# Type weights made by TensorE, and half of the look-ups issued inside the second layer of a graph network

## The diff under test

1. The type weights come from TensorE: `comp` is laid out as a block-diagonal tile, transposed, and multiplied with `basis` in eight products near the start; ScalarE takes them out, SyncE stores them to `wr_d` and reads them back as `Wr`. Their place moves to a part of `XD`, which ScalarE clears afterwards. Their transposes and products with `gat_w` move from group 14 to group 2 of layer 0, and all gathers from group 12 on wait for it.
2. Only the look-ups of groups 0 to 11 stand ahead of layer 1; those of group 12 + g are issued behind the gather of group g.
3. The dense steps are dealt out anew: 13 fewer at the type weights, 6 more between layers 0 and 1, 9 more in layer 1, 4 fewer in layer 2, 2 more in the scores.
4. The node scores of the attention move into the source-score stage, in three parts. The reciprocal of the softmax sum is now spread to the edges ahead of the final loop (a backward scan with a carry through TensorE).
5. In the final loop TensorE sums in PSUM what VectorE summed before: weighted edges plus own share, and then the sums plus the residual. VectorE takes the statistics, and ScalarE the normalised rows, from PSUM.

```diff
-        tail = G[:, 4 * HALF * D:]
-        bass_, WW, cmpb = places(tail, P, [NB * D, 2 * R * D, R * NB])
-        Wr, WrT = WW[:, 0:R * D], WW[:, R * D:2 * R * D]
+
+
+        PART = 4
+        IP = P // PART
+        LATE = 4 * (HALF - 3)
+        RELW, BT_cols = XD[:, LATE * D:(LATE + 2 * R) * D], XD[:, (LATE + 2 * R) * D:(LATE + 2 * R + IP) * D]
+        Wr, WrT = RELW[:, 0:R * D], RELW[:, R * D:2 * R * D]
+        BT = BT_cols[0:PART * NB, :]
+        SR_f, CT_f, CB_f = places(G[:, 4 * HALF * D:], P, [IP * D, PART * R, PART * NB])
+        SR, CT, CB = SR_f[0:PART * R, :], CT_f[0:PART * NB, :], CB_f[0:PART * R, :]
+        LATE_END = LATE + 2 * R + IP
...
-                    if l == 0 and s == HALF - 1:
+                    if l == 0 and s == 2:
...
-        DENSE = {0: lambda s: 2 if s < HALF - 1 else 1, "relations": 14, "between": 2, 1: lambda s: 1, 2: lambda s: int(s % 3 != 0)}
+        DENSE = {0: lambda s: 2 if s < HALF - 1 else 1, "relations": 1, "between": (0, 8, 2), 1: lambda s: 1 + int(s % 3 == 0), 2: lambda s: int(s % 2 != 0)}
...
-            (cut(bass_, D), basis.rearrange("b i o -> i b o")),
-            (cmpb, bcast(comp.rearrange("r b -> (r b)"))),
...
+            sp.wait_ge(parts_taken, 9)
+            sp.dma_start(wr_d, SR).then_inc(parts_stored, 16)
+            sp.wait_ge(parts_stored, 16)
+            for j in range(PART):
+                sp.dma_start(cut(Wr[j * IP:(j + 1) * IP, :], D), wr_d[j * R:(j + 1) * R, :].rearrange("r (i o) -> i r o", o=D)
+                             ).then_inc(parts_moved, 16)
...
-            for g in range(HALF - 3, HALF):
-                first_gathers(g)
-            g_.wait_ge(relation_done, 2)
-            for g in range(HALF, NG[0]):
+            g_.wait_ge(relation_done, 3)
+            for g in range(HALF - 3, NG[0]):
...
-            for t in range(T):
+            EARLY = 12
+            for t in range(GRP[1][EARLY][0]):
                 look_up(t)
-            g_.wait_ge(slots_found, T * 16)
+            g_.wait_ge(slots_found, GRP[1][EARLY][0] * 16)
 
             g_.wait_ge(rows_taken, FIRST[1])
             g_.wait_ge(table_stored, NG[0] * 16)
             for g in range(NG[1]):
+                if g >= EARLY:
+                    g_.wait_ge(slots_found, sum(GRP[1][g]) * 16)
                 gather("h", g, h_d, slot_i, g3, slot_bound)
+                if EARLY + g < NG[1]:
+                    t0, w = GRP[1][EARLY + g]
+                    for t in range(t0, t0 + w):
+                        look_up(t)
...
+            pe.wait_ge(bases_loaded, 2 * PART * 16)
+            nc.tensor.transpose(BK[4][0:PART * NB, 0:PART * R], CB, ident[0:PART * R, 0:PART * R]).then_inc(bases_combined, 1)
+            pe.wait_ge(parts_taken, 1)
+            for q in range(8):
+                if q >= 4:
+                    pe.wait_ge(parts_taken, q - 2)
+                nc.tensor.matmul(BK[1 + q % 4][0:PART * R, :], CT, BT[:, q * 512:(q + 1) * 512], start=True, stop=True).then_inc(bases_combined, 1)
+            pe.wait_ge(parts_taken, 9)
...
-                    pe.wait_ge(relation_terms, 2 * NB - 1)
+                    pe.wait_ge(parts_moved, PART * 16)
...
+                if kind == "scores" and s == 2:
+
+                    pe.wait_ge(attention_dve, 1)
+                    pe.wait_ge(back_taken, FIRST[3])
+                    for k in range(2):
+                        for h in range(H):
+                            last = nc.tensor.transpose(BK[k][0:T, h * P:(h + 1) * P], VAL[:, (k * H + h) * T:(k * H + h + 1) * T], ident[:, :])
+                    nc.tensor.transpose(BK[3][0:T, 0:P], repm[:, :], ident[:, :])
+                    nc.tensor.transpose(BK[3][0:T, P:P + T], mk_in[:, :], ident[0:T, 0:T])
+                    nc.tensor.transpose(BK[3][0:T, P + T:P + 2 * T], mk_out[:, :], ident[0:T, 0:T]).then_inc(node_parts, 1)
+                if kind == "scores" and s == 4:
+                    pe.wait_ge(node_ends, 1)
+                    nc.tensor.matmul(BK[2][0:T, 0:2 * H], mk_out[:, :], CE[:, :], start=True, stop=True).then_inc(node_parts, 1)
...
+            for g in range(-2, NG[3]):
+                if g + 2 < NG[3]:
+                    n, t0, w, c = group(3, g + 2)
+                    pe.wait_ge(weighted, g + 3)
+                    if g >= 0:
+                        pe.wait_ge(sums_ready, n - 1)
+                    for t in range(w):
+                        o = slice(t * P, (t + 1) * P)
+                        nc.tensor.matmul(BK[g % 2][:, o], XT[g % 2][:, o], ident[:, :], start=True, stop=False)
+                        last = nc.tensor.matmul(BK[g % 2][:, o], HT[g % 2][:, o], ident[:, :], start=False, stop=True)
+                    last.then_inc(weightedT, 1)
                 if 0 <= g + 1 < NG[3]:
                     n, t0, w, c = group(3, g + 1)
+                    k = (g + 1) % 2
                     if g >= 1:
+                        pe.wait_ge(final_rows, g)
+                    nc.tensor.matmul(BK[2 + k][:, 0:c], ident[:, :], XD[:, t0 * D:t0 * D + c], start=True, stop=False)
+                    pe.wait_ge(sums_ready, n + 1)
                     for t in range(w):
+                        o = slice(t * P, (t + 1) * P)
+                        last = nc.tensor.matmul(BK[2 + k][:, o], SUM[n % 2][:, o], ident[:, :], start=False, stop=(t == w - 1))
                     last.then_inc(sums_back, 1)
...
+            for j in range(PART):
+                act.dma_start(CB[j * R:(j + 1) * R, j * NB:(j + 1) * NB], comp).then_inc(bases_loaded, 16)
+                act.dma_start(cut(BT[j * NB:(j + 1) * NB, :], D), basis[:, j * IP:(j + 1) * IP, :]).then_inc(bases_loaded, 16)
...
+            for q in range(8):
+                act.wait_ge(bases_combined, q + 2)
+                nc.scalar.copy(SR[:, q * 512:(q + 1) * 512], BK[1 + q % 4][0:PART * R, :]).then_inc(parts_taken, 1)
...
+                    nc.scalar.activation(XD[:, LATE * D:LATE_END * D], ident[:, 0:1].broadcast_to([P, (LATE_END - LATE) * D]),
+                                         ACT.Copy, scale=0.0).then_inc(relation_done, 1)
...
-                        a = OT[(g - 1) % 4][:, t * D:(t + 1) * D]
-                        last = nc.scalar.activation(a, a, ACT.Identity, bias=nb[:, i + t:i + t + 1], scale=rs[:, i + t:i + t + 1])
...
-            def relation_term(b):
-                term = cut(Wr if b == 0 else WrT, D)
-                cmp3 = cmpb.rearrange("p (r b) -> p r b", b=NB)
-                nc.vector.tensor_tensor(term, bc_mid(bass_[:, b * D:(b + 1) * D], R), bc_in(cmp3[:, :, b], D),
-                                        ALU.mult).then_inc(relation_terms, 1)
-                v.wait_ge(relation_terms, max(2 * b, 1))
-                if b:
-                    nc.vector.tensor_tensor(Wr, Wr, WrT, ALU.add).then_inc(relation_terms, 1)
-                    v.wait_ge(relation_terms, 2 * b + 1)
...
+            def node_scores(part):
+
+
+                own_score, node_score = VAL[:, H * T:2 * H * T], VAL[:, 0:H * T]
+                if part == 0:
+                    v.wait_ge(back_taken, FIRST[3])
...
-                    if l == 0 and s < HALF - 1:
-                        for b in islice(terms, 2):
-                            relation_term(b)
...
+                    if s in (1, 3, 5):
+                        node_scores((s - 1) // 2)
...
+            link(nc.vector.tensor_tensor(cut(FM, P), cut(FM, P), bc_mid(repT, H), ALU.mult))
+            nc.vector.tensor_tensor(SF, SF, FM, ALU.mult)
+            for h in range(H):
+                o = slice(h * P, (h + 1) * P)
+                last = nc.vector.tensor_tensor_scan(BM[:, o][:, ::-1], fn[:, ::-1], FM[:, o][:, ::-1], 0.0, ALU.mult, ALU.add)
+            link(last)
+            nc.vector.tensor_copy(CE[:, 0:H], cut(BM, P)[:, :, 0]).then_inc(attention_dve, 1)
+            v.wait_ge(attention_pe, 4)
+            link(nc.vector.tensor_copy(CO[:, 0:H], BK[7][0:T, 0:H]))
+            for h in range(H):
+                o = BM[:, h * P:(h + 1) * P]
+                last = nc.vector.scalar_tensor_tensor(out=o, in0=lf[:, :], scalar=CO[:, h:h + 1], in1=o, op0=ALU.mult, op1=ALU.add)
+            link(last)
+            nc.vector.tensor_tensor(AL, AL, BM, ALU.mult).then_inc(attention_dve, 1)
...
+                    v.wait_ge(finals_loaded[g % 2], ((g + 2) // 2 + 1) * 16)
+                    nc.vector.tensor_tensor(heads(HT[g % 2][:, 0:c]), heads(XDT[g % 2][:, 0:c]), by_head(ESR, t0, w), ALU.mult
+                                            ).then_inc(weighted, 1)
...
-                    i, o, tl = g % 2 * 4, OT[g % 4][:, 0:c], HT[g % 2][:, 0:c]
-                    v.wait_ge(attention_act, 4)
+                    i = g % 2 * 4
                     v.wait_ge(sums_back, g + 1)
-                    if g >= 4:
-                        v.wait_ge(scattered[g % 4], sum(GRP[3][k][1] for k in range(g % 4, g, 4)) * 16)
-                    nc.vector.tensor_tensor(heads(o), heads(BK[2 + g % 2][:, 0:c]), by_head(RD, t0, w), ALU.mult)
```

(122 more changed lines are left out.)

40 lines of the change are left out of this document (13 added, 27 removed).

## The program it belongs to

```python
N = 50000; E = 12500; D = 128; R = 8; HEADS = 4; NUM_BASES = 20
# first network: embedding, then two layers
h = node_feat @ W_emb + b_emb
for l in range(2):
    W = einsum('rb,bdf->rdf', w_coe[l], bases[l])          # 4 bases
    msg = einsum('nd,rdf->rnf', h, W)[etype, src] * norm
    h = relu(batchnorm(segment_sum(msg, dst) + h @ self_loop[l]))
x = layernorm(x + h)
# second network: mean by type, then attention
W = einsum('rb,bio->rio', comp, basis)                     # 20 bases: the "weights of the types"
for r in range(R):
    out = out + mean_over_edges_of_type_r(x[src]) @ W[r]
h = out + x @ root + bias1
xl = (h @ gat_w).reshape(N, 4, 32)
alpha = leaky_relu(a_src[s2] + a_dst[d2])                  # own edge added, softmax over each destination
out = segment_sum(xl[s2] * softmax(alpha)[:, :, None], d2)
x = layernorm(x + out + gat_bias)
```

## Baseline

| what | before |
|---|---|
| time, median of 3 | 1604.17 us |
| the profiled execution's own time | 1601.12 us |
| its span | 1599.3 us |
| TensorE busy | 1160.9 us (73%) |
| VectorE busy | 1076.2 us (67%) |
| ScalarE busy | 726.6 us (45%) |
| GpSimd busy | 847.5 us (53%) |
| granted TensorE clock, mean | 0.872 |
| moved by DMA | 190.02 MB, mean 119 GB/s |

### One profiled run, no edit

How to read it: one execution, slowest core, us unless ns; L and a number is a source line. 1 busy time by engine, 2 the same in 40 slices (tenths; PEclk the granted TensorE clock), 3 DMA queues, 4 the chain that set the end, 5 groups by cost and what they waited for, 6 DMA issues and landing times. The chain is left out here.

```text
span 1599.3 us, 19571 instructions
## 1 busy us (share of the span) xinstructions
PE 1160.9 (73%) x5406; PEld 751.1 (47%) x5406; DVE 1076.2 (67%) x2679; ACT 726.6 (45%) x1994; POOL 847.5 (53%) x802
## 2 busy tenths in 40 slices
PE   0159988088988943999999799999999888423331
PEld 0035555055655432556666556666555766312220
DVE  5968886044644431899999666666665577679995
ACT  0014655046744341677777733333333677403332
POOL 2777787733777777777000377700000477505665
PEclk9969999589999975999999799999999898655555
DMA  6165886244675441688886322222222233102221
GB/s 149 46 188 151 164 166 163 70 124 141 174 214 175 146 122 34 193 230 234 225 224 179 103 72 72 70 62 65 60 65 52 82 109 91 59 7 61 83 80 48
DMA packets 187680, 190.02 MB, mean 119 GB/s; under 512 B 27013, under 2 KB 148111, under 8 KB 187446
## 3 DMA queue, kind: packets, MB, share of 16 engines
q1 hardware_dynamic: 158262, 164.54, 36.6%
q0 software_dynamic: 25184, 21.18, 5.4%
q10 hardware_dynamic: 4128, 3.07, 0.9%
HBM read 141.53 MB, written 64.86 MB: 129 GB/s over the span
## 5 line engine op out<-in xcount | busy, mean ns | idle before, releaser
L489 POOL DMA_INDIRECT G<-l_d,slot_i x98 | 101.7, 1038 | 249.7 <-issue 249.7
L1126 DVE TENSOR_TENSOR CBM<-CBM,EW 128x2048 f32<-128x2048 f32 (+1 forms) x50 | 112.5, 2251 | 143.2 <-ACT EW L841 132.6
L489 POOL DMA_INDIRECT G<-y_d,slot_i x98 | 105.4, 1076 | 167.2 <-issue 167.2
L788 ACT ACTIVATE m<-BK 128x3 f32<-128x3 f32 x131 | 22.3, 170 | 354.8 <-PE BK L599 354.3
L670 PE MATMUL BK<-CBM,V 128*128 128x512 f32 (+1 forms) x400 | 183.4, 602 | 0.0
L662 PE MATMUL BK<-CBM,V 128*128 128x512 f32 (+1 forms) x400 | 172.3, 583 | 0.0
L594 PEld LDWEIGHTS BK<-KC,pT 128*128 128x128 f32 x782 | 109.8, 202 | 108.0 <-issue 106.5
L544 POOL DMA_INDIRECT out<-CBM,lead_i x98 | 96.8, 988 | 104.6 <-ACT CBM L940 81.5
L594 PE MATMUL BK<-KC,pT 128*128 128x129 f32 x782 | 119.4, 291 | 43.8 <-DVE Z L1103 42.7
L489 POOL DMA_INDIRECT G<-in_x,src_i x98 | 107.2, 1094 | 69.5 <-ACT V L904 38.9
L1085 DVE TENSOR_TENSOR var<-BK,m 128x3 f32<-128x3 f32 x131 | 20.7, 158 | 181.9 <-ACT m L788 181.3
(11 more groups left out here) (285 smaller groups left out, 2691.9 us busy)
## 6 DMA issues: line engine op xcount, KB each, us to landing
CBM<-cb_d SPq DMA_DIRECT2D x48, 1024.0 KB, 7.6
XB<-in_x SPq DMA_DIRECT2D x130, 192.0 KB
out<-Z SPq DMA_DIRECT2D x130, 192.0 KB
xs_d<-G SPq DMA_DIRECT2D x24, 256.0 KB, 7.3
hT_d<-EW SPq DMA_DIRECT2D x24, 256.0 KB, 2.4
h_d<-EW SPq DMA_DIRECT2D x24, 256.0 KB, 3.4
EW<-hT_d SPq DMA_DIRECT2D x24, 256.0 KB, 3.9
EW<-xs_d SPq DMA_DIRECT2D x24, 256.0 KB, 7.8
```

What stands on the lines that cost most here:

```text
L489: g_.indirect_dma_start(out=to[:, t, :], out_offset=None, in_=table, in_offset=bass.IndirectOffsetOnAxis(ap=idx[:, t:t + 1], axis=0), boun ...
L1126: nc.vector.tensor_tensor(cb, cb, bc_mid(XT[n % 2][:, 0:c], B), ALU.mult).then_inc(coefs_applied, 1)
```

## Expected

Before the attention, GpSimd's look-ups and the full TensorE and VectorE were taken to limit in turn; in the final loop VectorE, then GpSimd's scatters. 1604 - 95 + 30 - 14 - 7 - 19 = 1499 us; predicted 1500, range 1472 to 1540.

## Timing with the edit

Change in run time: -5.5%.

| what | before | after |
|---|---|---|
| time, median of 4 | 1604.22 us (1602.81 to 1606.73) | 1516.78 us (1513.60 to 1519.23) |
| the profiled execution's span | 1599.3 us | 1516.9 us |
| TensorE busy | 1160.9 us (73%) | 1208.3 us (80%) |
| VectorE busy | 1076.2 us (67%) | 977.6 us (64%) |
| ScalarE busy | 726.6 us (45%) | 726.8 us (48%) |

The ratio is 0.9452 with a 95% interval of 0.9428 to 0.9476: the change takes 87.4 us off the medians, and the two profiled executions are 82.4 us apart. The busy times do not tell where the gain came from. TensorE works 47 us more than before and GpSimd 15 us more; what fell for them is the time in which they waited. VectorE works 99 us less, and what that is worth has to be read stage by stage.

The account below looks back on a forecast made before the run.

Parts of the forecast that it names:

- the two limits: Before the attention, GpSimd's look-ups (133 us in all) leave engines idle; inside the second layer TensorE and VectorE are both full.
- the full 107 us: Ahead of the second layer: GpSimd about 107 us earlier, from the 38.9 us wait and 50 look-ups (68 us) removed.
- 95 us up to the second layer: Gain counted ahead of the second layer, below 107 us because first-layer rows must finish and eight residual-stream steps stand between.
- a danger to the coefficients: At the start: the weights' load, store and reload hold up the coefficients by 60 us, part of the slower case.
- nine more steps inside the second layer, +30 us: Second layer: nine more residual-stream steps, each about 3.4 us, add 30 us.
- three products of 275 ns: Part of one residual-stream step, with two products of 486 ns and smaller ones, about 3.4 us together.
- forecast 14: Third layer: four fewer residual-stream steps, -14 us.
- a way to slower: Start, second layer and final loop: late coefficients, starving look-ups and TensorE at low clock together give 1615 us; slower, chance 0.02.
- the stand of GpSimd: First layer: GpSimd's 38.9 us wait until ScalarE has taken the type weights out is removed from the path.
- attention and final loop, -26 us: Attention about -7 us, as node scores leave VectorE's chain; final loop -19 us, set by GpSimd's scatters.
- a higher clock: Final loop: TensorE gains eight real products a group and fits only if its clock, 0.5 there, rises.
- the 150 of the prediction: Final loop: 25 groups go from about 150 to 131 us, -19 us.

## Afterwards

### Why the prediction was nearly right

**The outcome and its main cause.** The forecast was 1500 us, with a range of 1472 to 1540; the kernel took 1516.8 us. Most of the gain of 87 us is time that GpSimd's queue of indirect transfers no longer keeps the other engines waiting ahead of the second layer (layer 1). Each of its transfers takes 1.0 us and 0.3 us to the next. 50 look-ups went out of this stretch, and so did a stand of 38.9 us until the type weights were there. The first gather of the second layer moved from 619.4 to 531.8 us, and the 46.9 us that TensorE stood without work ahead of that layer are gone. With all look-ups ahead of the second layer again, the changed kernel took 1565.6 us, 49 more. With a like wait of 32.7 us put back in the middle of the first layer it took 1547.0 us, 30 more. The stages behind the third layer gave another 21 us by themselves, and the start took some 6 back, as the first gather came 6.4 us later. These prices depend on one another and do not add up to the gain exactly. What the new deal of the dense steps and the type weights from TensorE are worth by themselves stays open, as no run had one of them alone.

**Right: the two limits.** The prediction said that TensorE was empty for want of look-ups, and that less than the full 107 us (38.9 for the stand, 68 for 50 look-ups) would come off, because the rows of the first layer and eight dense steps then stand in the way. In the changed kernel GpSimd waits 3.8 us for the rows of the first layer, and TensorE begins the second layer with no wait for gathered rows.

**The step that was mis-sized: 95 us up to the second layer.** GpSimd's first gather of that layer came 87.6 us earlier, and TensorE's first transposes, at which the engines' work on it begins, 72 us (625.7 to 553.7 us). Two things were missed and one was counted too low.
- The start became later. The loads of `basis` and `comp` kept SyncE's last edge load in issue for 13.2 in place of 5.7 us. The first gather moved from 33.4 to 39.8 us, and as GpSimd's queue runs with hardly a gap from there, all that follows moved with it. With those loads held back until the edge tiles had landed, the kernel took 1507.8 us, 9 less; its first gather is at 29.3 us, ahead of the kernel before, where the same bytes of `basis` are loaded beside the edges as well. The prediction named the loads only as a danger to the coefficients.
- GpSimd's 294 gathers and scatters ahead of the look-ups were busy 330.4 in place of 321.9 us, 8.5 more. Why, the runs don't show.
- The eight dense steps stand in full between the layers. GpSimd gathers from 531.8 us on, and TensorE was at these steps until 553.7 us, 21.9 us behind the first gather, where it had been 6.3 us before. They aren't lost, though. While they run, the gathers get a lead.

**Right in direction, too dear: nine more steps inside the second layer, +30 us.** From TensorE's first transposes to the first gather of the third layer it took 298.1 in place of 275.0 us, +23, though look-ups now stand between the gathers. The price of one step, 3.4 us, came out by luck. The prediction counted three products of 275 ns in it; the rows show each float32 product twice, so it is six such records, and the records of one group overlap. In TensorE's timeline one step follows another every 3.5 us. The third layer got 12.2 us shorter (forecast 14).

**Not foreseen: the split of the look-ups alone is worth little.** Put into the kernel before by itself it took 1587.5 us, 14 to 20 us faster, not 49. The second layer grew from 281 to 303 us, with TensorE waiting 23.3 us for gathered rows, since look-ups and gathers together take GpSimd some 11.5 us a group, slightly more than the engines need, and it had hardly a lead. With seven dense steps moved ahead of that layer as well, the waits fell to 10.0 us and the time to 1560.9 us. The prediction had this starving only as a way to slower, and of the 1615 us that it gave for that case only one of three terms, 60 us, has a size of its own. In the changed kernel the waits are down to 0.5 us. It has eight dense steps ahead of the layer, and nine more inside it, which bring the need of the engines to 298.1 / 25 = 11.9 us a group; which of the two does more, no run separates.

**Right: the stand of GpSimd counts nearly in full.** The prediction took the 38.9 us of it, until the type weights were taken out, off as they stood. A wait of 32.7 us in the same place cost 30.2 us, although other engines had work meanwhile. TensorE starved for 12.3 us of it at once, and began the second layer 12.9 us later. The rest came off the lead that the gathers later need: the second layer took 15.0 us longer.

**Right in kind, a little dear: attention and final loop, -26 us.** Measured -4.5 and -15.8 us (forecast -7 and -19), and 21 us with this part alone in the kernel before. VectorE's three wide operations left the loop, and GpSimd's scatters became the limit (1.31 us each, 127.5 us for the loop, forecast 131). The prediction said that TensorE would fit only at a higher clock, and the granted clock rose from 0.50 to 0.91; at 0.50 its work there would have taken about 81.5 x 0.91 / 0.50 = 148 us, an estimate, longer than the loop. A record of 128 columns took 275 ns, where transposes had taken 421 to 436. The loop before took 143 us, not the 150 of the prediction, whose own figure of 5.6 us a group makes 140 for 25 groups, so the gain was smaller.

### What to carry to other kernels

A queue that issues without a gap is a path of its own: list its instructions in order, and count a thing taken out of it up to the point where its consumers have other work, no further. A feed that is just as fast as its consumer needs a lead, and independent work that is put ahead of the stage buys it: with seven dense steps moved there the waits for gathered rows fell from 23.3 to 10.0 us. Count such work apart from the lead, though, as it also fills time in which an engine stood empty. Large loads at the start can hold up the few small loads on which everything depends: issue them behind those, which gave 9 us here.

### What the runs showed of the hardware

- The issue of a DMA of a few hundred bytes held SyncE's queue for 13.2 us (16.8 to 30.0 us) right behind and beside ScalarE's issue of eight loads (10.6 to 19.2 us), four of them of 320 KB each. It was 5.7 us before the change, when the same bytes of `basis` were one load, and 3.8 us with those loads held back. The Trainium skill, "DMA: Bandwidth & Descriptors", section "Issuing engines are not separate DMA queues", says that DMAs of all issuing engines run on the same 16 DMA engines and interleave. The 3.8 us with the loads held back, against 13.2, fit that; whether the queue's time in issue is due to the number of transfers or to their size, no run here shows.
- The granted clock in the final loop rose from 0.50 to 0.91 (0.89 with that part alone) when TensorE's busy time there rose from 42 to 81 us. Five products a group came into the loop and its eight transposes became products, and still the scatters, 1.31 us apart, set its pace.
- A real float32 product stands twice in TensorE's records, a transpose once: 98 products of 128 columns in the final loop left 196 records, and the 294 transposes of gathered rows in the three layers left 294.
- An indirect transfer of 128 rows costs GpSimd a median of 997 ns, for gathers of 512 B rows and for 4 B look-ups alike. With 0.3 us between two, the number of tiles is what counts and not the bytes. Rare ones take up to 3.1 us, and bring the mean in a stretch with both kinds to 1.44 us with the gap.
